# Projections before causal attention: queries made from the key weight, values by seven products of quarters

## What was changed

Scores are now (x Wk) times x transposed: the key weight is loaded as it stands, not transposed, and Q = x Wk is made in 32 tiles of 128 by 512, copied by ScalarE as fp32 and stored to DRAM; later its blocks are loaded and split as x was before for the queries. The split x of all four token blocks (XT) takes the place of K. V is made behind Q, in eight rounds of seven products of quarters (four token blocks by two halves), 12 matmuls of 512 columns each. For that VectorE makes four sums of quarters of x (SORDER; those of two blocks are made from x loaded again, kind "s") and four of Wv, and adds up the products. Two blocks of V go through DRAM. A weight unit (a list of pieces in FOURS, WU) is loaded as one piece of 1 MB, summed in place and finished before the next begins; five of the twelve (UNIT_A) move into the query chunks 11 to 7 of attention. The diff, cut to its core:

```diff
+    FOURS = [("x", 0, 0, 0), ("x", 0, 1, 1), ("x", 2, 0, 0), ("x", 2, 1, 1), ("wv", 0, 0, 0), ("wv", 1, 0, 1),
+             ("wv", 2, 0, 0), ("x", 3, 0, 1), ("x", 3, 1, 0), ("wv", 3, 0, 1), ("u", 0, 0, 0), ("u", 1, 0, 1),
+             ("u", 2, 0, 0), ("u", 3, 0, 1), ("s", 2, 0, 0), ("s", 2, 1, 1), ("u", 4, 0, 0), ("s", 1, 0, 1),
+             ("s", 1, 1, 0), ("u", 5, 0, 0), ("u", 6, 0, 0)]
+    OLD4 = [max((m for m in range(n) if FOURS[m][3] == FOURS[n][3]), default=None) for n in range(len(FOURS))]
...
+    UNIT_A = {11: 7, 10: 8, 9: 9, 8: 10, 7: 11}
...
+    SORDER = [(0, "x"), (3, "x"), (2, "s"), (1, "s")]
...
+    PRODV = {1: ("11", 0), 2: ("12", 1), 3: (2, 2), 4: ("22", 6), 5: (3, 3), 6: (0, 4), 7: (1, 5)}
+    ORDER_V = (1, 6, 7, 5, 2, 4, 3)
+    GROUP = {1: 0, 2: 0, 6: 1, 7: 2, 5: 3, 3: 3, 4: 4}
...
+        def load_v(t):
+            for h in range(2):
+                dst = V[t][h].rearrange("p c w -> p (c w)")
+                sy.dma_start(out=dst, in_=vs_d[t - 2, h, :, :]).then_inc(ld_v[t - 2], 16)
...
                 load_unit(4)
+                load_slot(0, 3, ld_wm)
+            elif q == LAST:
+                load_slot(0, 6, ld_wg)
+                load_slot(0, 2, ld_wg)
...
-        for ss in range(2, 16):
-            kind, h, tt = proj(ss)
...
-                        a = tuple(y[:, cc, j * 128:(j + 1) * 128] for y in x)
-                        b = tuple(y[:, cc, h * 512:(h + 1) * 512] for y in WV)
-                    mm = triple(PS[(ss % 2) * 4 + j], a, b, cc == 0, cc == NCH - 1)
-                    if cc == NCH - 1:
-                        mm.then_inc(pe_p, 1)
+        for t in range(1, 4):
+            x = XT[t]
+            for j in range(8):
+                te.wait_ge(a_q, 8 * (t - 1) + j + 1)
+                for i, cc in enumerate(CC):
+                    if j == 0 and i % 2 == 0:
+                        te.wait_ge(v_x, x_done(t, i // 2))
+                    mm = triple(PS[j], wq_at(i, j), (x[0][:, cc, :], x[1][:, cc, :]), i == 0, i == 7)
+                mm.then_inc(pe_p, 1)
...
+        def product_v(v, k):
+
+            t, u = v_block(v), v % 2
+            what, w = PRODV[k]
+            ps, turn = vbank(v, k), vturn(v, k)
+            if k == 2:
+                te.wait_ge(av_u1, v + 1)
+            elif k == 3:
+                te.wait_ge(vv, v_summed(v, 22))
+            elif turn < 8:
+                te.wait_ge(a_q, 24 + turn + 1)
+            else:
+                v_read(te.wait_ge, turn - 8)
+            if v == 0 and k == 1:
+                te.wait_ge(v_wp, WU.index(("wv", 3)) + 1)
+            elif v == 0 and k == 6:
+                te.wait_ge(v_w, WU.index(("wv", 3)) + 1)
+                te.wait_ge(v_sl, 8)
+            elif u == 0 and k == 6:
+                if t > 0:
+                    te.wait_ge(v_sl, 12 if t == 2 else 16)
+                else:
+                    te.wait_ge(ld_s0, 16)
+            c = slice(u * 128, (u + 1) * 128)
+            for p in range(4):
+                a = operand(t, p, what)
+                mm = triple(ps, (a[0][:, c], a[1][:, c]), (WY[w][:, 0, p, :], WY[w][:, 1, p, :]),
+                            p == 0 and k not in (2, 3), p == 3, k in (2, 3))
+            mm.then_inc(pe_v, 1)
+
...
+        def t_sums(k):
+
+            ve.wait_ge(a_w, k + 1)
+            ve.wait_ge(v_wp, k + 1)
+            b11, b21, b22, b12 = (pieces(k)[:, i, :] for i in range(4))
+            ve.tensor_tensor(b11, b12, b11, op=ALU.subtract).then_inc(v_step, 1)
+            ve.tensor_tensor(b12, b22, b12, op=ALU.subtract).then_inc(v_step, 1)
+            done[0] += 2
+            ve.wait_ge(v_step, done[0])
+            step(ve.tensor_tensor(b22, b22, b11, op=ALU.subtract))
+            ve.tensor_tensor(b21, b21, b22, op=ALU.subtract).then_inc(v_ts, 1)
+
...
+        def s_sums(i):
+
+            t, p, kind = s_unit(i)
+            x = x_at(t, p, kind)
...
-            step(ve.tensor_tensor(UT[:, 0:512], b12, b11, op=ALU.subtract))
-            ve.tensor_tensor(UT[:, 512:1024], b22, UT[:, 0:512], op=ALU.subtract).then_inc(v_ut, 1)
-            for m, f in enumerate((b11, b21, b22)):
-                ve.wait_ge(a_w, 5 * u + m + 1)
-                minus(ol[:, m, :], oh[:, m, :], f)
-            ve.wait_ge(v_ut, 2 * u + 1)
-            ve.wait_ge(a_w, 5 * u + 4)
-            step(minus(flat(ol, 3, 5), flat(oh, 3, 5), UT))
...
+        def vu2(v):
+            ve.wait_ge(pe_v, v_made(v, 6))
+            ve.wait_ge(av_u1, v + 1)
+            if v > 0:
...
+        def v_sum(v, c):
+            k = {22: 5, 21: 4, 12: 3}[c]
+            o = (22, 21, 12).index(c)
+            if v == 0 and o > 0:
+                ve.wait_ge(st_q[o - 1], 16 * 16)
+            elif v > 0:
+                ve.wait_ge(v_p, 4 * (v - 1) + TIMES_V.index(c) + 1)
+            ve.wait_ge(pe_v, v_made(v, k))
+            ve.wait_ge(vv, v_summed(v, "u3"))
+            add_v(QOUT[o], QSN[1 if c == 12 else 2], vbank(v, k), vv)
+
+        def low_v(v, c):
...
+            weights(k)
+        for i in range(8, 12):
+            s_sums(i)
+        for v in range(8):
+            k = {1: ku(4), 4: ku(5), 5: ku(6)}.get(v)
+            i = {2: 12, 3: 14}.get(v)
+            if v > 0:
+                low_v(v - 1, 12)
+            else:
+                low_s(8)
+                low_s(9)
+            if k is not None:
+                low_plain(k)
+            if i is not None:
+                s_sums(i)
+                s_sums(i + 1)
+            vu2(v)
+            if k is not None:
+                t_sums(k)
+            if i is not None:
+                low_s(i)
+            vu3(v)
+            v_sum(v, 22)
+            if i is not None:
+                low_s(i + 1)
...
+                    if q in UNIT_A:
+                        low_plain(ku(UNIT_A[q]))
+                        t_sums(ku(UNIT_A[q]))
+                if i == 1 and q in UNIT_A:
+                    low_sums(ku(UNIT_A[q]))
...
+        def q_evict(n):
+            sc.wait_ge(pe_p, n + 1)
+            if n >= 10:
+                sc.wait_ge(st_q[n % 2], 16 * (n // 2))
+            sc.copy(q_out(n), PS[n % 8]).then_inc(a_q, 1)
...
+        def q_store(n):
+            sc.wait_ge(a_q, n + 1)
+            t, j = n // 8, n % 8
+            dst = q_d[j * 128:(j + 1) * 128, t * 512:(t + 1) * 512]
+            sc.dma_start(out=dst, in_=q_out(n)).then_inc(st_q[n % 2], 16)
...
+        sc.wait_ge(pe_v, v_made(7, 4))
         high_st(*N["xq0"])
...
+            if q in UNIT_A:
+                high_t(ku(UNIT_A[q]))
             softmax(SCORES[q], after(q))
+            if q in UNIT_A:
+                store_unit(UNIT_A[q])
...
+    shared = {"wk": np.ascontiguousarray(wat[:D]), "wv": flip(wat[D:]), "fr": flip(L0_ffn_W_r), "fk": flip(L0_ffn_W_k),
```

More of the change, by code:

```diff
@@ new lines, in build_program, with slots, two @@
+    XS1 = at("XS1", [128, 4096], F32, oE + 16 * KB).rearrange("p (s w) -> p s w", w=512)
+    def slots(name, offs):
+        return [at(f"{name}{m}", [128, 4096], BF16, o).rearrange("p (h c w) -> p h c w", h=2, w=512)
+                for m, o in enumerate(offs)]
+    WQ = [[at(f"WQ{i}{n}", [128, 1024], BF16, (oD + i * 4 * KB if i < 6 else oB + i * 4 * KB) + e * 2 * KB)
+           for e, n in enumerate("HL")] for i in range(NCH)]
+    def two(name, off):
+        return at(name, [128, 8192], BF16, off).rearrange("p (m h c w) -> p m h c w", m=2, h=2, w=512)
@@ L203, in add, with quarters, unit_of @@
         CH.extend(items)
-    def unit(u):
-        d, p = (fk_d, fr_d, fv_d)[u // 4], u % 4
-        add(f"u{u}", [("w", d[c * 128:(c + 1) * 128, h * 512:(h + 1) * 512], u) for c in (p, p + 4) for h in range(2)])
+    def quarters(d, p):
+        return [d[c * 128:(c + 1) * 128, h * 512:(h + 1) * 512] for c, h in ((p, 0), (p + 4, 0), (p + 4, 1), (p, 1))]
+    def unit_of(u):
+        return quarters((fk_d, fr_d, fv_d)[u // 4], u % 4)
     def mixed(x):
@@ L212, in mixed, with ring_place @@
                       for e, c in enumerate((p + 4, p))])
[L214 to L228, removed]
+    add("xq3", [xs(q_d, 3, cc, XQ[3]) for cc in range(NCH)])
+    add("xq0", [xs(q_d, 0, cc, XQ[0]) for cc in range(NCH)])
+    add("xq2", [xs(q_d, 2, cc, XQ[2]) for cc in range(NCH)])
+    add("xq1a", [xs(q_d, 1, cc, XQ[1]) for cc in range(4)])
+    add("xq1b", [xs(q_d, 1, cc, XQ[1]) for cc in range(4, 8)])
     for x in range(32):
         mixed(x)
-    PLACE, NTH, OLD, last = [], [], [], {}
+    def ring_place(n):
+        return n % NST if n < N["m0"][0] else (n - N["m0"][0]) % 4
+    PLACE, NTH, OLD, last, times = [], [], [], {}, {}
     for n in range(len(CH)):
-        i = n % NST if n < N["m0"][0] else (n - N["m0"][0]) % 4
+        i = ring_place(n)
         PLACE.append(i)
         OLD.append(last.get(i))
-        NTH.append(1 if OLD[n] is None else NTH[OLD[n]] + 1)
         last[i] = n
+        times[i] = times.get(i, 0) + 1
+        NTH.append(times[i])
     def landed(wait, n):
@@ new lines, in build_program, with ku, four, four_landed @@
```

(290 more changed lines are left out.)

501 lines of the change are left out of this document (286 added, 215 removed).

## What the kernel has to compute

```python
kv = x @ W.T                       # x: 2048 x 1024 on a core, W: 2048 x 1024
K, V = kv[..., :d], kv[..., d:]
scores = x @ K.T + causal_mask     # the query is x itself
attn_out = x + softmax(scores) @ V
x = layernorm(x + attn_out)
xr = mu_r * x + (1 - mu_r) * x_prev          # x_prev: the row before
xk = mu_k * x + (1 - mu_k) * x_prev
out = sigmoid(xr @ W_r.T) * (square(relu(xk @ W_k.T)) @ W_v.T)
y = layernorm(x + x + out)
```

## Baseline

| | before |
|---|---|
| time, median of 3 runs | 1160.04 us (1155.42 to 1242.58) |
| profiled execution, its own time | 1155.7 us |
| span of its slowest core | 1154.1 us |
| TensorE matmul busy (PE) | 1141.4 us, 99% |
| weight load busy (PEld) | 599.4 us, 52% |
| VectorE busy (DVE) | 609.5 us, 53% |
| ScalarE busy (ACT) | 447.9 us, 39% |
| GpSimd busy (POOL) | 279.7 us, 24% |
| moved by DMA | 182.77 MB, 158 GB/s |

### Its profile

How to read it: one execution, slowest core, us unless ns; L and a number is a source line. 1 busy time by engine, 2 the same in 40 slices (tenths; PEclk the granted TensorE clock), 3 DMA queues, 4 the chain that set the end, 5 groups by cost and what they waited for, 6 DMA issues and landing times.

```text
span 1154.1 us, 18363 instructions; the slowest of 8 cores (1151.5 to 1154.1 us)
## 1 busy us (share of the span) xinstructions
PE 1141.4 (99%) x6143; PEld 599.4 (52%) x6143; DVE 609.5 (53%) x907; ACT 447.9 (39%) x737; POOL 279.7 (24%) x354
## 2 busy tenths in 40 slices
PE   9999999999999999999999999999999999999996
PEld 3444444444444455454454557888874444444442
DVE  4556455642353233454323467776666665576864
ACT  4444233331232021222211334666564452346664
POOL 0000000000000011122111235532333334279882
PEclk9999999999999999999999999999999999999998
DMA  7555366662253161476656665776446654677662
GB/s 186 152 169 186 89 200 201 201 174 101 77 162 96 21 114 57 118 176 157 148 121 170 178 183 152 226 210 195 139 130 184 190 175 127 176 226 216 241 222 89
DMA packets 141932, 182.77 MB, mean 158 GB/s; under 512 B 44048, under 2 KB 95504, under 8 KB 141840
## 3 DMA queue, kind: packets, MB, share of 16 engines
q1 hardware_dynamic: 134512, 155.92, 47.3%
q0 software_dynamic: 7328, 25.69, 7.5%
HBM read 108.18 MB, written 64.49 MB: 150 GB/s over the span
## 4 chain that ended last, share of the span: by engine, by line
PE 91%; POOL 3%; DVE 2%; DMA 2%; issue 1%; ACT 0%; DVEq 0%; POOLq 0%; SPq 0%; ACTq 0%
PE ps L736 25%; PE ps L737 25%; PE ps L738 25%; PE ps L904 3%; PE ps L903 3%; PE ps L905 3%; PE ps L906 3%; PE ps L902 3%; PE ps L907 3%; DMA TP<-ka 1%; PE ps L825 1%; POOL X L684 1%; POOL SU L669 1%; POOL SU L670 1%; DMA STG<-x 0%
## 5 line engine op out<-in xcount | busy, mean ns | idle before, releaser
L669 POOL TENSOR_TENSOR SU<-TP 128x256 f32<-128x256 f32 x48 | 42.5, 885 | 181.2 <-DVE TP L1084 135.9
L1143 DVE TENSOR_TENSOR OUT<-SN,ps 128x512 f32<-128x512 f32 x94 | 64.0, 681 | 35.8 <-PE ps L738 34.7
L637 POOL DMA_DIRECT2D Z<-xtok x16 | 8.9, 555 | 289.2 <-PE ps L738 288.3
L1143 DVE TENSOR_TENSOR SN<-SN,ps 128x512 f32<-128x512 f32 x72 | 49.2, 683 | 36.6 <-PE ps L738 35.7
L706 POOL DMA_DIRECT2D x1t<-XTS x32 | 24.5, 767 | 173.7 <-ACT XTS L1349 172.9
L1333 ACT ACTIVATE PROB<-ps,NEGM 128x512 f32<-128x512 f32 (+3 forms) x36 | 22.6, 633 | 102.8 <-DVE NEGM L1036 102.8
L1349 ACT COPY XTS<-ps 128x512 f32<-128x512 f32 x32 | 18.4, 585 | 111.4 <-PE ps L825 111.4
L1068 DVE SCALAR_TENSOR_TENSOR Z<-ps,RZ,Z 128x512 f32<-128x512 f32 x16 | 12.0, 749 | 73.8 <-PE ps L907 71.7
L1455 ACT ACTIVATE OUT<-OUT 128x512 f32<-128x512 f32 x32 | 20.1, 628 | 62.7 <-DVE OUT L1143 62.7
L670 POOL TENSOR_TENSOR SU<-TP 128x256 f32<-128x256 f32 x48 | 42.1, 877 | 6.9
L684 POOL TENSOR_TENSOR X<-X,RR 128x512 f32<-128x512 f32 x30 | 40.8, 1373 | 11.1 <-DVE RR L1185 11.0
(11 more groups left out here) (449 smaller groups left out, 3502.4 us busy)
## 6 DMA issues: line engine op xcount, KB each, us to landing
STG<-x1t SPq DMA_DIRECT2D x64, 256.5 KB, 5.0
STG<-x SPq DMA_DIRECT2D x56, 256.0 KB, 5.5
WA<-wc SPq DMA_DIRECT2D x28, 512.0 KB, 6.9
Z<-xtok POOLq DMA_DIRECT2D x16, 512.0 KB, 4.7
x<-Z POOLq DMA_DIRECT2D x16, 512.0 KB, 4.9
x1t<-XTS POOLq DMA_DIRECT2D x32, 256.0 KB, 2.8
ka<-OUT SPq DMA_DIRECT2D x32, 256.0 KB, 3.3
r<-OUT SPq DMA_DIRECT2D x32, 256.0 KB, 3.0
```

The costliest lines, as they stand in the source:

```text
L669: step(gp.tensor_tensor(s1, a21, a22, op=ALU.add))
L1143: ve.tensor_tensor(out, a, ps, op=ALU.add).then_inc(count, 1)
```

## Measured

Run time went up by 2.3%.

The changed kernel took 1186.24 us in the median of 4 runs (1177.48 to 1335.46), the kernel before 1157.8 us beside it; the ratio is 1.0227, 95% interval 1.0148 to 1.0307. Some executions, those above 1190 us among them, were disturbed on one die; the ratios leave them out, and of the run with eight units out only the other two times are given. The profiled execution took 1186.45 us.

What follows compares the result with a forecast made beforehand. TensorE was taken to bound the kernel where the change acts. From 1158 us, 20.6 us of matmuls off gives about 1137, plus 3 us of small waits: 1140 us predicted, range 1134 to 1153, with 0.83 for within 2%.

Steps and rivals of the forecast that it cites:

- The saving: In the projections: 96 matmuls of 0.215 us leave, 20.6 us, all on the path that sets the end.
- its slower case: VectorE's and ScalarE's fixed orders lock; hand-over to attention holds TensorE 10 us; end near 1185 us; over 2% slower: 0.07.
- both fit: VectorE's added work fits: some 125 us in the 165 us Q stretch, 13.3 us with a unit in an 18 us V round.
- small waits: 3 us added: block 1's first use, value blocks and Q through DRAM, units between row maxima of chunks 8 and 7.
- the risk: In attention: units put between the row maxima of short chunks 8 and 7, counted within 3 us of small waits.
- The rival sentence: V rounds and attention: locked orders hold TensorE 4 to 5 us per unit, hand-over 10; near 1185 us; over 2% slower: 0.07.

## Looking back

### Why the prediction was wrong

**The main cause.** The change made the kernel slower because the weight units, in their new places and with one output buffer, put chains of waits in front of TensorE's next work, and these cost more than the matmuls that it saved. With three units beside Q and five in attention left out altogether, the kernel took 1142.06 and 1145.32 us; with them 1186.24 us. On the mean core of the profiled executions the 20.6 us came off, and 43 us came on: 25.7 us ahead of the product of probabilities with V, 13.3 us in attention, 3.9 us behind it. Of the 25.7 us, 12.8 are one wait at the seam between the Q tiles and the value rounds, and 6.2 are waits for copies of Q shortly before; with the eight units out neither is left on any core.

**The saving was right.** The prediction counted 96 matmuls of 0.215 us, 20.6 us. With the eight units out, the product with V starts 18.0 us earlier than in the kernel before (357.6 against 375.6 us). Q through DRAM, the x sums and the value rounds work: in the rounds TensorE waited 1.0 us on core 0, and at the hand-over to attention, for which the prediction named 10 us in its slower case, none is listed.

**The step that failed: "both fit".** The prediction summed VectorE's busy time while the Q tiles are made, 125 us of 165, and concluded that the work fits. The sum was not too small: up to 187 us, when TensorE ran dry, VectorE on core 0 had been busy for 108.7 us. It left out what ScalarE waits for between two pieces of work. In the changed kernel a unit's four sums have one output buffer; on core 0 a turn is 1.9 us of ScalarE, 2.3 us of VectorE, 1.2 us to the issue, and a store of 8.4 to 8.6 us, 14 us in all, where ScalarE's order allows 10.3 us, the time of two Q tiles. So Q's copies fall behind, and when the last unit is done seven tiles leave through two buffers, five of them each behind a store of 2.0 to 6.0 us, while TensorE stands for 14.2 us. The rows of before showed busy times of the units, but these told nothing of the one buffer: before, the first six units alternate between two places in SBUF, after, seven units share one. Its reuse time had to be worked out from the diff, and the transfers' length from stores and loads in the trace. The Trainium skill, "TensorE: Matmul & The Clock Gate", section "Architectural detail", says that ScalarE and VectorE take their instructions strictly first in, first out; the trace agrees, with copies of finished Q tiles held behind a cast that waited 9.4 us.

**How far the seam is shown.** With the units' stores reading another tile, so that nothing waits for them, the product with V started 9.5 us earlier; with four buffers for Q 8.4 us; with both 15.3 us (1165.67 us); with units 1 to 3 beside Q, and the five in attention, out 23.1 us. What TensorE waited for, in us on the mean of the eight cores:

| | copies of Q | copy of the first value product | VectorE's sums of products |
|---|---|---|---|
| after | 6.2 | 12.8 | 0.6 |
| stores from another tile | 0.1 | 11.9 | 0.6 |
| four Q buffers | 2.3 | 0.8 | 9.9 |
| both | 0.0 | 3.6 | 3.4 |
| eight units out | 0.0 | 0.0 | 0.9 |

So each edit removes one of the waits, and another one behind it stays or takes over. With four buffers for Q it is VectorE that is late: the last input sums stand in its order ahead of the sums of products, and wait for x to be loaded again into the input buffer that the third unit has just left (11.1 to 15.3 us on the eight cores). With the stores' wait gone a unit's own load of 12.8 us stands in its place. No run changed these loads alone, so the share of each in the 7.8 us between 15.3 and 23.1 is not settled; that this part too comes with the units is shown. The two buffers of Q and their stores hold TensorE only when the units have made the copies late: with the units out, stores of up to 7.1 us cost it nothing.

The Trainium skill, "DMA: Bandwidth & Descriptors", section "Anatomy of one DMA", gives for GpSimd's path about 2.0 us plus the bytes at 436 GB/s; by it a Q tile of 256 KB, stored here from ScalarE's queue, would take 2.6 us, an estimate from that page. The trace has 2.0 to 2.4 us for those that ran nearly alone, and 4.7 to 7.6 us for others at the seam: for the first the figure holds roughly, for the others it doesn't.

**Attention: the right place, the wrong size.** The prediction put the units between the row maxima of the short chunks among its 3 us of small waits. The five units in attention cost 13.3 us. With their work left out and their transfers kept, attention went back to 330.2 us from 343.4, so work it is, with what it waits for, and not traffic. The chain of the changed kernel on core 0 shows it in a chunk:

```profile
646.74 6.02 DMA PT<-PH
...
659.93 1.76 DVE UOP1L L1200
661.79 0.69 DVE WS L1228
...
664.77 1.91 ACT UOT1H L1651
666.98 2.00 issue
...
672.06 7.67 DMA PT<-PH
```

From one transpose of probabilities (PT) to the next it is 25.3 us, and from 659.9 to some 669 us of them are the unit (the row called issue is VectorE at the rests of the sums), inside the loop of maximum, exponential, transpose and rows. The same step in both kernels, from one negative maximum (NEGM) to the next on core 0, first before, then after:

```profile
634.05 0.16 DVE L1036 TENSOR_REDUCE NEGM<-MX 128x1 f32<-128x2 f32 x1
...
655.53 0.15 DVE L1036 TENSOR_REDUCE NEGM<-MX 128x1 f32<-128x2 f32 x1
```

```profile
643.56 0.15 DVE L1391 TENSOR_REDUCE NEGM<-MX 128x1 f32<-128x2 f32 x1
...
668.98 0.15 DVE L1391 TENSOR_REDUCE NEGM<-MX 128x1 f32<-128x2 f32 x1
```

That is 21.5 us before, with TensorE full, and 25.4 us after. Chunks get shorter as attention goes on, and the first units cost nothing: from 380 to 600 us, in which the first two units of attention are begun, no core lists a wait of TensorE, and on core 0 all of them lie between 640 and 690 us, in the chunks with the last units. That is where the prediction saw the risk. Moving the unit behind the first probabilities did not help (1171.96 us against 1165.67): there too it stood in the loop, and the transposes came later; as that run moved loads and stores as well, why is not shown.

**The rival sentence** of the prediction, with a chance of 0.07 for slower by over 2%, named 1185 us, by orders of VectorE and ScalarE that lock into each other. Its kind was right, and that its sum meets the 1186.24 us is luck. It counted 4 to 5 us for each of eight units, three in the value rounds and five in attention, and 10 us at the hand-over to attention. Attention took 13.3 us in place of 20 to 25, the value rounds 0.6 us on the mean core and the hand-over nothing, and the seam, the largest part, is not in it.

**Why the time moved more than the mean.** The mean span grew by 22.4 us, the time of the slowest core by 28 to 31 us. The cores spread, 1168.6 to 1184.9 us after against 1151.5 to 1154.1 us before, and the waits differ with them: those for copies of Q sum to 1.6 us on core 0 and to 13.8 us on core 6, the slowest.

What stays open: the last 2 to 4 us behind attention, there in all changed runs. In the changed kernel 1.9 us of it, on the mean core, are one wait of TensorE for the last rows of attention; nothing was run on it.

### What to carry to other kernels

When work is moved beside a busy TensorE, don't ask whether the other engines' busy times fit; write down one turn of each single buffer (write, issue, store, landing under the stretch's traffic) and set it against the time that the engine's fixed order gives it. What TensorE needs next (here the copies out of PSUM) must not stand behind a wait for a transfer that it doesn't need. When one wait is removed, look for the next one behind it before its whole length is counted as gain. And in a loop of softmax and transposes, extra work is free only as long as the loop with it is shorter than TensorE's time for a chunk: here it was in the first chunks with a unit, and not in the last.

### What the runs showed of the hardware that was not expected

After 14.2 us without a matmul on core 0, the next matmuls came every 0.43 us, from 201.1 to 206.8 us, at a granted clock of half the full one (0.50 from 190 to 200 us, 1.2 GHz), and then every 0.215 us again. The idle time thus cost about 3 us more than it shows as a wait.

A store of a Q tile (256 KB) took 6.0 us on core 0 when issued at 186.9 us and 2.0 us when issued at 195.2 us. While the first ran the core's DMA moved 195 GB/s, while the second ran 129 GB/s, which is the 256 KB of the store alone. At the seam of cores 0 and 6 all stores of 2.0 to 2.4 us ran at 108 to 129 GB/s, and all of 4.7 to 7.2 us at 195 to 257 GB/s.
